# Row maxima of the first query half: one mask matmul and one reduction in place of four fused mask-and-maximum instructions

## The diff under test

For banks 0 to 3 TensorE first writes the causal mask into the whole bank, as it did for half of banks 4 to 11, and adds the scores of the heads to it. VectorE then takes the maxima of the four heads with one reduction, where it had one memset and four fused instructions (add the mask, take the maximum, write one column).

```diff
@@ VectorE, step M
-                        if n >= 4:
-                            dve.tensor_reduce(row_max[:, 1, 2 * n - 8:2 * n - 6],
-                                              s1[:, n % S1_RING, :].rearrange("p (h k) -> p h k", h=2), AX_X, ALU.max)\
-                               .then_inc(s1_emptied, 1)
-                        else:
-                            dve.memset(max_spare[:, n:n + 1], 0.0)
-                            for m in range(4):
-                                at = s1[:, n % S1_RING, m * P:(m + 1) * P]
-                                last = dve.tensor_tensor_reduce(at, at, mask_qk[:, :], 1.0, LOWEST, ALU.add, ALU.max,
-                                                                row_max[:, 0, 4 * n + m:4 * n + m + 1])
-                            last.then_inc(s1_emptied, 1)
+                        i, first, heads = (0, 4 * n, 4) if n < 4 else (1, 2 * n - 8, 2)
+                        dve.tensor_reduce(row_max[:, i, first:first + heads],
+                                          s1[:, n % S1_RING, :].rearrange("p (h k) -> p h k", h=heads), AX_X, ALU.max)\
+                           .then_inc(s1_emptied, 1)
@@ TensorE, max_scores
-                if i == 1:
-                    pe.matmul(by_head[:, :, P:S], ident_b[:, :], mask_qk[:, :].unsqueeze(1).to_broadcast([P, 2, P]),
-                              start=True, stop=False, skip_group_check=True)
+                pe.matmul(by_head[:, :, keys - P:keys], ident_b[:, :],
+                          mask_qk[:, :].unsqueeze(1).to_broadcast([P, len(heads), P]),
+                          start=True, stop=False, skip_group_check=True)
                 for m, h in enumerate(heads):
                     last = pe.matmul(by_head[:, m, :], q_stack[0:QK_ROWS, slot.par, h, i * P:(i + 1) * P],
-                                     k_stack[0:QK_ROWS, slot.par, h, 0:keys], start=(i == 0), stop=True,
+                                     k_stack[0:QK_ROWS, slot.par, h, 0:keys], start=False, stop=True,
                                      skip_group_check=True)
```

More of the change, by code:

```diff
@@ L38 @@
 MASKED = -1e30
-LOWEST = -3e38
 Q_BLOCKS = (0, 0, 1, 1, 0, 2)
@@ L257, in build @@
         spare = sb("spare", [P, 1])
-        max_spare = sb("max_spare", [P, 4])
         stage = ps("stage", [P, 3, 512])
```

## What the kernel has to compute

```python
# 16 heads of 16 features; S = 256 rows (tokens) of an image, D = 256
h = wavelet_reweighted(x)
q, k, v = heads(layernorm(h) @ Wq.T), heads(... @ Wk.T), heads(... @ Wv.T)
score = einsum('bhnd,bhmd->bhnm', q, k) / 4
score = where(tril(ones((S, S))), score, -inf)      # causal
attn = softmax(score, axis=-1)                      # subtracts each row's maximum
h = h + einsum('bhnm,bhmd->bhnd', attn, v) @ Wo.T
h = h + tanh(layernorm(h) @ wo.T + c_final @ uo.T + bo)
# c_final: a scan over the images, in each step
#   c = sigmoid(f) * c + sigmoid(i) * tanh(g), f, i, g from layernorm(h) and c
```

## Baseline

| | |
|---|---|
| time, median of 3 (lowest to highest) | 676.63 us (675.66 to 677.25) |
| profiled execution: time, span | 675.95 us, 673.6 us |
| mean granted TensorE clock | 0.931 |
| TensorE matmul / VectorE / ScalarE / GpSimd busy | 512.9 / 506.7 / 302.6 / 206.2 us |
| chain that ended last | PE 40%, DVE 36%, issue 13%, POOL 4%, ACT 3%, DMA 2% |
| fused instruction L880, 128x128 | x256, 65.1 us busy, mean 326 ns |
| its read of the result, L880 | x256, 36.0 us busy, mean 141 ns |
| reduction L872, 128x512 to 128x2 | x128, 83.1 us busy, mean 680 ns |
| mask matmul L1079, 512 columns | x192, 61.3 us busy, mean 320 ns |

### Its profile

One profiled execution on the slowest core, in us unless ns is written; L12 is line 12 of the kernel. 1 busy time (PEld: TensorE's weight loads), 2 busy tenths in 40 slices (PEclk: granted clock), 3 DMA queues, 4 the chain that ended last, 5 costly groups with the idle time before them and its releaser, 6 DMA issues.

```text
span 673.6 us, 13938 instructions
## 1 busy us (share of the span) xinstructions
PE 512.9 (76%) x4600; PEld 419.3 (62%) x4600; DVE 506.7 (75%) x1661; ACT 302.6 (45%) x628; POOL 206.2 (31%) x294
## 2 busy tenths in 40 slices
PE   0044778989798979897989789888989898796620
PEld 0032546877686858685768677766868787665620
DVE  7827497878897887878887789778878787833177
ACT  1221535464546443644555354545464645342142
POOL 7641432435143331613171517051430000000034
PEclk9996978999999988998999899998999999988675
DMA  7122323042303230331214030513041303011025
GB/s 280 70 76 80 109 82 111 1 144 63 112 1 113 93 100 11 85 118 43 69 38 137 31 109 0 153 52 110 0 141 32 97 1 96 5 60 63 1 78 171
DMA packets 48196, 52.89 MB, mean 79 GB/s; under 512 B 5520, under 2 KB 43024, under 8 KB 47888
## 3 DMA queue, kind: packets, MB, share of 16 engines
q1 hardware_dynamic: 48144, 52.31, 25.3%
HBM read 15.33 MB, written 11.53 MB: 40 GB/s over the span
## 4 chain that ended last, share of the span: by engine, by line
PE 40%; DVE 36%; issue 13%; POOL 4%; ACT 3%; DMA 2%; DVEq 1%; ACTq 0%; POOLq 0%
PE stage L959 24%; DVE row_max L872 7%; PE s L1054 4%; PE pv L1101 4%; DVE row_inv L897 4%; PE stage L953 2%; POOL ln L479 2%; PE s L1082 2%; PE s L1079 2%; DVE tok_x L408 2%; DVE hidden L809 2%; DVE ln L484 2%; POOL ln L477 1%; ACT xn L492 1%; PE s L1051 1%
## 5 line engine op out<-in xcount | busy, mean ns | idle before, releaser
L737 ACT ACTIVATE probs<-s 128x512 f32<-128x512 f32 x192 | 109.7, 597 | 72.9 <-PE s L1082 72.7
L477 POOL TENSOR_TENSOR ln<-mv,eps 128x2 f32<-128x2 f32 x32 | 12.8, 401 | 406.6 <-DVE mv L471 406.6
L959 PE MATMUL stage<-xt_hi,w_hi 128*128 128x256 f32 x320 | 101.0, 316 | 12.4 <-DVE xt_lo L854 10.7
L872 DVE TENSOR_REDUCE row_max<-s 128x2 f32<-128x512 f32 x128 | 83.1, 680 | 26.7 <-PE s L1054 26.7
L959 PE MATMUL stage<-xt_hi,w_lo 128*128 128x256 f32 x320 | 93.8, 293 | 0.0
L959 PE MATMUL stage<-xt_lo,w_hi 128*128 128x256 f32 x320 | 93.5, 292 | 0.0
L1079 PE MATMUL s<-mask_kq,ident_b 128*128 128x256 bf16 (+1 forms) x192 | 61.3, 320 | 22.8 <-DMA q_stack<-max_rows 20.3
L1054 PE MATMUL s<-k_stack,q_stack 96*128 96x256 bf16 (+1 forms) x512 | 75.1, 258 | 4.6 <-DMA k_stack<-k_parts 2.2
L959 PEld LDWEIGHTS stage<-xt_hi,w_hi 128*128 128x128 f32 x320 | 64.3, 201 | 19.5 <-DVE xt_lo L854 13.0
L880 DVE CUSTOM_DVE_ANT_0 s<-s,mask_qk 128x128 f32<-128x128 f32 x256 | 65.1, 326 | 12.3 <-issue 11.3
L1082 PE MATMUL s<-q_stack,k_stack 98*128 98x256 bf16 (+1 forms) x512 | 73.4, 250 | 0.0
(11 more groups left out here) (128 smaller groups left out, 1246.4 us busy)
## 6 DMA issues: line engine op xcount, KB each, us to landing
q_stack<-q_parts SPq DMA_DIRECT2D x96, 128.0 KB, 2.4
k_stack<-k_parts SPq DMA_DIRECT2D x96, 128.0 KB, 2.4
tok_x<-x_in SPq DMA_DIRECT2D x8, 512.0 KB, 3.4
scratch<-tok_x SPq DMA_DIRECT2D x8, 512.0 KB, 2.6
hidden<-scratch SPq DMA_DIRECT2D x64, 64.0 KB, 2.3
out<-xo SPq DMA_DIRECT2D x16, 256.0 KB, 2.1
spill<-hidden SPq DMA_DIRECT2D x12, 256.0 KB, 2.2
q_stack<-spill SPq DMA_DIRECT2D x2, 1024.0 KB, 5.6
```

Of the source, the lines that this page charges most:

```text
L737: act.activation(probs[:, n % PROB_RING, :], s2[:, n % 2, :], ACT.Exp, scale=SCALE)\
L872: dve.tensor_reduce(row_max[:, 1, 2 * n - 8:2 * n - 6], s1[:, n % S1_RING, :].rearrange("p (h k) -> p h k", h=2), AX_X, ALU.max)\
L959: last = pe.matmul(dst, lhs, rhs, start=(n == 0), stop=(n == len(terms) - 1))
```

## A guess before measuring

TensorE was taken to bound the kernel where the change acts: masks add 12.3 us, vanished waits take off 4.3 us, leaving 8.0 us more than before. Forecast 684.5 us, between 678 and 691, slower with 0.84.

## Timing with the edit

The kernel now needs 0.71% more time.

The changed kernel takes 681.08 us (median of 5, 680.98 to 684.28) against 676.63 us: 1.0071 times as long, 95% interval 1.0050 to 1.0093. It is slower by 0.7%; the forecast was 684.5 us. The profiled execution took 681.07 us, its span is 678.8 us (before 675.95 and 673.6), the mean granted TensorE clock 0.939 (before 0.931).

What follows compares the result with a forecast made beforehand.

Steps and rivals of the forecast that it cites:

- TensorE sets the pace there, and a mask costs 0.22 us on the chain: From 359.92 to 371.93 us, up to bank 5, the chain lies on TensorE; four masks add 0.88 us an image.
- Fourteen images pay it in full, 12.3 us: In fourteen of sixteen images back jobs fill TensorE beside the scores, so masks cost 14 x 0.88 = 12.3 us.
- VectorE's saving only lengthens waits: One reduction a bank saves VectorE 0.29 us, 18.6 us in all, nearly all only lengthening its wait before bank 5.
- The first images about pay for themselves: In the first two images scores run against VectorE alone; there the faster maximum about pays for the mask.
- Taking off TensorE's 4.3 us of waits for the fused maxima: TensorE's waits for fused maxima, 2.6 and 1.7 us over the run, may go entirely, subtracting 4.3 us.

## Looking back

### Why the prediction was right in sign and near in size

**The main cause.** The change is slower because its four mask matmuls an image lie on TensorE's chain. To price them, take kernels whose VectorE loop isn't fetched again in each round. Moving the old kernel's loop by 64 tiny instructions does that, and brought it from 677.9 to 667.1 us. On that base the masks alone, with the fused maxima kept, gave 682.2 us; the reduction alone, without masks, 660.7 us; both, which is the change, 681.1 us. So the masks cost 15.0 us with the fused maxima (10 to 19 us by the spread of the base, four executions) and 20.4 us with the reduction. The whole change loses 14.0 us against the base. Of these some 9.5 are hidden, because the measured kernel before paid for having its loop fetched again in each round, and the changed kernel doesn't. What is left is the measured +4.5 us.

**TensorE sets the pace there, and a mask costs 0.22 us on the chain: right.** At full clock an image without wavelet work went from 14.48 to 15.36 us, 0.88 us for four masks. The row that the forecast took the 0.22 us from was a mask of 256 columns that followed matmuls of another shape; one of 512 columns, at 360.81 us in the same slot, took 0.22 us as well, so the figure stands.

**Fourteen images pay it in full, 12.3 us: mis-sized against the kernel before.** Six of the fourteen have wavelet work beside them. In those VectorE's little shift instruction was held by GpSimd until its run of multiplications ended (1.02 us instead of 0.15 us), and the stretch was 15.40 us long already; with the masks it was 15.49 us. So the term is 8 x 0.88 + 6 x 0.09 = 7.6 us at full clock, and the traces show 8.7 us with the clock in it. Starting GpSimd's run later in the old kernel took the hold away and made that stretch 14.50 us long, which confirms it, although the whole kernel did not gain (677.6 us). Against the kernel with the reduction alone, where that stretch is 14.6 us long, the masks do cost about 0.9 us at full clock in an image of either kind. The Trainium skill, in the summary of "SBUF — State Buffer", says that where VectorE has two SBUF inputs while GpSimd's instruction reads SBUF, the second to issue waits until the first has finished; the 1.02 us that ended within 0.01 us of GpSimd's run agree with it.

**Stretches at the lower clock were not in the sum.** In both kernels three of the fourteen stretches, each with wavelet work, had a granted clock of 0.90, which is partly 1.2 and not 2.4 GHz. Before they took 16.4 to 16.7 us, after 17.0 to 17.1 us: 0.5 us more, where one at full clock pays 0.09. In the changed kernel such a stretch began with TensorE little used ahead of it, 0.84 us in 2 us (columns: window, us, busy time of TensorE, clock, DMA share, GB/s):

```profile
396.00:398.00 2.00, 0.84 (x6) 0.98 0.60 196
398.00:400.00 2.00, 2.00 (x21) 0.50 0.03 9
400.00:402.00 2.00, 2.00 (x16) 0.66 0.00 0
```

That does not tell which stretches get it: TensorE was busy for 0.96 to 1.00 us of the 2.5 us ahead of the three slow ones, and for 0.99 us ahead of two that ran at full clock. Which images get one differs between the kernels' traces; the reduction alone had none in its trace, the same kernel with 32 memsets an image had two. So part of the masks' price is not to be given to single instructions. Between the traces of the reduction alone and of the whole change, 21.5 us apart in span, some 9 us go with the lower clock: 1.5 us more than the masks' 0.9 in each of three stretches with wavelet work, and 4.1 us in three of the stretches between.

**VectorE's saving only lengthens waits: half right.** Its waits for scores grew from 26.7 us, with 12.3 us ahead of the fused instructions, to 57.1 us, and with the masks in place the reduction is worth 1.1 us (682.2 to 681.1 us), which the spread of both does not tell from nothing. But that holds only with the masks. Without them the reduction was worth 6.4 us (667.1 to 660.7 us), most of it in the six wavelet images, which shrank by 0.8 us each, because VectorE's statistics and with them GpSimd's run came 0.8 us earlier. The masks use up just the room that the faster maxima open. The saving itself was put too low: it set the fused bank's 0.98 us from start to start against the reduction's 0.69 us of busy time, but the next instruction starts 0.61 us behind a reduction, which makes 0.37 us a bank, some 24 us in all and not 18.6.

**The first images about pay for themselves: right. Taking off TensorE's 4.3 us of waits for the fused maxima: wrong.** The first transposes of the back jobs start 0.2 us later with the change. All seven of those waits stood ahead of them, within the first 113 us, so they belonged to the images that the forecast had already called even. They went, and nothing came of it. Without that subtraction the forecast would have been 12.3 us slower and not 8.0.

**What was missing: the loop's instructions.** The forecast counted VectorE's instructions by their busy time only. The old loop of 263 instructions drew instruction packets in every round and stopped VectorE for 1.5 to 2.5 us at each of four returns. The change, whose loop has 199 instructions and begins 128 instructions earlier, does neither. It is not the number or kind of instructions as such: the same number put back as memsets or as small fused instructions, with the loop beginning 24 or 64 instructions earlier than the old one, left the packets away (680.1 us for the change with memsets; 664.9 us for the reduction with small fused ones), and moving that last kernel's loop to the old start brought them back, at 672.7 us. The price of the fetching is 10.8 us in the old kernel (677.9 to 667.1), 7.8 in the one with small fused instructions (672.7 to 664.9) and 6.4 in the one with the masks alone (688.5 to 682.2). The Trainium skill, in "Advanced Engine Details and Errata", section "ISA Cache", gives the engines other than TensorE a cache of 32 KB in two lines of 16 KB, 256 instructions each. A loop just over one line that fits or not by where it starts would agree in kind, but no run here shows the lines or where they begin.

The forecast of 684.5 us thus came near partly by luck, with errors of opposite sign: the loop's fetching left out, worth some 6 to 11 us in the change's favour, and masks that cost 15 us or more on an equal loop, where it had put 12.3 us less 4.3 us.

**Left open.** At which starts the loop is fetched anew was not mapped: a loop of 263 instructions was fetched anew at one start, and not at starts 64 and 24 instructions ahead of it and 64 behind it. Whether a loop of 199 would be fetched anew at the old start was not tried, so it is not shown whether the change's shorter loop or its earlier start ended the fetching. What picks the images that run at the lower clock stays open as well.

### What to carry to other kernels

Before work is moved from one engine to another, read which of the two the chain runs on in each kind of iteration: here the sending engine had 1 to 2 us of idle time an image and the receiving one none, and the parts alone misled (reduction -16.5 us, masks +11.3 us, together +4.5 us), because the reduction alone also ended the repeated fetching and the masks alone did not. Where an engine stands still at a loop's return with nothing to wait for while an instruction queue moves packets, put a few dozen harmless instructions ahead of the loop into idle time and time it again. Here that was worth 10.8 us of 677.9 by the medians (1.3% by the ratio of the runs, 0.7% to 1.9%), more than the change itself, and any comparison of two programs of different length has to have it taken out.

### What the runs showed of the hardware that I had not expected

- Where a loop of 263 instructions starts in VectorE's program decided whether its instructions were fetched again in every round. The same 263 instructions drew 20 instruction packets of about 8 KB (0.16 MB) between 230 and 510 us at one start, and none 64 instructions later; with them each return of the loop cost VectorE 1.5 to 2.5 us.
- A VectorE instruction on two columns took 1.02 us instead of 0.15 us while GpSimd multiplied, and ended within 0.01 us of GpSimd's run.
- 32 one-column memsets an image on VectorE in idle time cost nothing that could be measured (660.7 us with and without).
